# TensorE's part of an edge sort: a loop with a body of six groups in place of a written-out program

## The edit

Each of the four step functions takes a second argument k, a plain number congruent to g modulo 6, by which tiles and banks are chosen, while g may be an expression of the loop's register and is used in the semaphore targets. Groups 0 to 3 stay written out, groups 4 to 51 run in 8 rounds of a loop whose body holds six groups, and group 52 and the ends are written out again. The orders of the matmuls, the buffers and the other engines' programs are the same.

```diff
 SORTED = 3 * BLOCKS
 ALL_FIELDS = FIELDS * BLOCKS
 KINDS = 3
+FIRST_LOOPED = 4
 BEFORE = T - 1
 HALF_T = T // 2
 
             pe.wait_ge(s_h_kept, FILLS)
 
 
-            def count_base(g):
+            def count_base(g, k=None):
+                k, steady = (g, g >= 2) if k is None else (k, True)
                 pe.wait_ge(s_blk, g + 1)
-                if g >= 2:
+                if steady:
                     pe.wait_ge(s_base_kept, W_STEPS + g - 1)
                 for t in range(T):
-                    ins = pe.matmul(ps[:, g % 2, 0:BLOCKS], tri[:, :], blk_hot[g % KINDS][:, :, t], start=(t == 0), stop=(t == T - 1))
+                    ins = pe.matmul(ps[:, k % 2, 0:BLOCKS], tri[:, :], blk_hot[k % KINDS][:, :, t], start=(t == 0), stop=(t == T - 1))
                 ins.then_inc(s_base, 1)
 
-            def sum_ranks(g):
+            def sum_ranks(g, k=None):
+                k, steady = (g, g >= 2) if k is None else (k, True)
                 pe.wait_ge(s_scan, 2 * g + 2)
-                if g >= 2:
+                if steady:
                     pe.wait_ge(s_rank, g - 1)
                 for b in range(BLOCKS + BEFORE):
-                    ins = pe.matmul(ps[:, 6 + g % 2, 0:T], ident_bf, rank_parts[:, b, :], start=(b == 0), stop=(b == BLOCKS + BEFORE - 1))
+                    ins = pe.matmul(ps[:, 6 + k % 2, 0:T], ident_bf, rank_parts[:, b, :], start=(b == 0), stop=(b == BLOCKS + BEFORE - 1))
                 ins.then_inc(s_ranked, 1)
 
-            def fill_slots(g):
+            def fill_slots(g, k=None):
+                k, steady = (g, g >= 2) if k is None else (k, True)
                 pe.wait_ge(s_fld, g + 1)
                 pe.wait_ge(s_pos, 2 * g + 2)
                 pe.wait_ge(s_dpos, g + 1)
-                if g >= 2:
+                if steady:
                     pe.wait_ge(s_meta, 2 * g - 2)
-                of = field[g % 2]
+                of = field[k % 2]
                 for t in range(T):
-                    hot = pos_hot[g % 2][:, t, :]
-                    pe.matmul(ps[:, 2 + g % 2, 0:P], of[:, 0:P, t], hot, start=(t == 0), stop=False)
-                    ins = pe.matmul(ps[:, 2 + g % 2, P:2 * P], of[:, ALL_FIELDS - P:ALL_FIELDS, t], hot, start=False, stop=(t == T - 1))
+                    hot = pos_hot[k % 2][:, t, :]
+                    pe.matmul(ps[:, 2 + k % 2, 0:P], of[:, 0:P, t], hot, start=(t == 0), stop=False)
+                    ins = pe.matmul(ps[:, 2 + k % 2, P:2 * P], of[:, ALL_FIELDS - P:ALL_FIELDS, t], hot, start=False, stop=(t == T - 1))
                 ins.then_inc(s_perm, 1)
 
-            def turn_slots(g):
+            def turn_slots(g, k=None):
+                k, steady = (g, g >= 2) if k is None else (k, True)
 
                 pe.wait_ge(s_meta, 2 * g + 2)
-                if g >= 2:
+                if steady:
                     pe.wait_ge(s_rowc, g - 1)
-                pe.matmul(ps[:, 4 + g % 2, 0:SORTED], stage[:, 0, :], to_slot[:, :], start=True, stop=False)
-                pe.matmul(ps[:, 4 + g % 2, 2 * BLOCKS:SORTED], stage[:, 1, :], to_weight[:, :], start=False, stop=True).then_inc(s_rowt, 1)
+                pe.matmul(ps[:, 4 + k % 2, 0:SORTED], stage[:, 0, :], to_slot[:, :], start=True, stop=False)
+                pe.matmul(ps[:, 4 + k % 2, 2 * BLOCKS:SORTED], stage[:, 1, :], to_weight[:, :], start=False, stop=True).then_inc(s_rowt, 1)
 
             pe.wait_ge(s_const, 7)
+            def sort_group(g, k=None):
+                at = g if k is None else k
+                if k is not None or g + 1 < GROUPS:
+                    count_base(g + 1, None if k is None else at + 1)
+                sum_ranks(g, k)
+                if k is not None or g >= 1:
+                    fill_slots(g - 1, None if k is None else at - 1)
+                if k is not None or g >= 2:
+                    turn_slots(g - 2, None if k is None else at - 2)
+
+            BODY = 2 * KINDS
+            LOOPS = (GROUPS - 1 - FIRST_LOOPED) // BODY
             count_base(0)
-            for g in range(GROUPS):
-                if g + 1 < GROUPS:
-                    count_base(g + 1)
-                sum_ranks(g)
-                if g >= 1:
-                    fill_slots(g - 1)
-                if g >= 2:
-                    turn_slots(g - 2)
+            for g in range(FIRST_LOOPED):
+                sort_group(g)
+            with pe.Fori(0, LOOPS) as i:
+                for k in range(FIRST_LOOPED, FIRST_LOOPED + BODY):
+                    sort_group(BODY * i + k, k)
+            for g in range(FIRST_LOOPED + BODY * LOOPS, GROUPS):
+                sort_group(g)
             fill_slots(GROUPS - 1)
             turn_slots(GROUPS - 2)
             turn_slots(GROUPS - 1)
```

## The computation

```python
h = maximum(layernorm(x), 0)
# attention: score = h[src] @ a_src + h[dst] @ a_dst
edge_e  = exp(-leaky_relu(score, 0.2)) * edge_weight
h_prime = segment_sum(edge_e[:, None] * h[dst], src, 6250)
# three layers:
msg  = relu(x[src] + edge_attr)
aggr = segment_sum(msg, dst, 6250)
```

## The kernel as it stood

| what | value |
|---|---|
| device time, median of 3 runs | 4134.6 us (4131.91 to 4135.04) |
| the profiled execution: its time, its span | 4134.18 us, 4132.4 us |
| instructions | 151502 |
| busy: TensorE (PE) | 3881.8 us, 94% |
| busy: VectorE (DVE) | 3557.3 us, 86% |
| busy: ScalarE (ACT) | 3082.9 us, 75% |
| busy: GpSimd (POOL) | 2886.7 us, 70% |
| mean granted TensorE clock | 0.957 of full speed |

### Its profile

The page is one execution under the profiler, slowest core; times in us unless marked ns, Lnnn a source line. Parts: engine busy times, 40 slices in busy tenths (PEclk is TensorE's granted clock), DMA queues, the critical chain, the costliest instruction groups (busy, mean ns, idle before and its releaser), DMA issues.

```text
span 4132.4 us, 151502 instructions
## 1 busy us (share of the span) xinstructions
PE 3881.8 (94%) x50474; PEld 3750.6 (91%) x50475; DVE 3557.3 (86%) x6822; ACT 3082.9 (75%) x7853; POOL 2886.7 (70%) x2598
## 2 busy tenths in 40 slices
PE   3999997999999999969999999899999989999998
PEld 2899997999999999969999999689999968999996
DVE  7899985777777777768888889799999989999997
ACT  3899984677777777767677767678888867888886
POOL 2388884777777777766777777367777736777773
PEclk7888888999999999979999999999999999999999
DMA  9987889998889888869999999689999958999995
GB/s 142 254 269 257 281 276 337 233 255 250 247 249 248 250 248 247 249 197 305 306 318 318 311 314 327 194 285 317 318 306 319 313 182 270 318 316 317 313 319 184
DMA packets 710002, 1132.45 MB, mean 274 GB/s; under 512 B 157402, under 2 KB 535084, under 8 KB 709564
## 3 DMA queue, kind: packets, MB, share of 16 engines
q1 hardware_dynamic: 493068, 787.26, 56.9%
q10 hardware_dynamic: 133200, 176.14, 17.4%
q0 software_dynamic: 83552, 166.66, 12.7%
HBM read 883.83 MB, written 246.33 MB: 273 GB/s over the span
## 4 chain that ended last, share of the span: by engine, by line
PE 50%; POOL 23%; issue 10%; DMA 7%; DVE 5%; SPq 2%; ACT 1%; DVEq 0%; ACTq 0%; POOLq 0%; PEld 0%; PEldq 0%
POOL attr_by_slot L892 20%; PE ps L2028 16%; PE ps L2048 12%; PE ps L2072 6%; POOL unit_x L956 3%; PE ps L1879 3%; DMA src_row<-rows_by_group 3%; PE ps L1899 2%; PE ps L1900 2%; PE ps L2051 2%; DMA unit_x<-gin_rows,unit_src 2%; PE ps L1887 2%; DMA attr_by_slot<-late_attr,late_ridx 2%; PE ps L2119 2%; PE ps L1951 1%
## 5 line engine op out<-in xcount | busy, mean ns | idle before, releaser
L956 POOL DMA_INDIRECT unit_x<-gin_rows,unit_src x1449 | 1458.9, 1007 | 495.3 <-issue 351.0
L892 POOL DMA_INDIRECT attr_by_slot<-abuf,ridx x1020 | 1286.6, 1261 | 452.7 <-issue 308.6
L2028 PE MATMUL ps<-x_parts,src_turned 128*128 128x128 bf16 x15876 | 1136.1, 221 | 25.6 <-ACT ps L1173 22.0
L2028 PEld LDWEIGHTS ps<-x_parts,src_turned 128*128 128x128 fp8e4 x15876 | 948.2, 99 | 72.0 <-issue 29.2
L1173 ACT ACTIVATE ps<-sums 128x512 f32<-128x512 f32 x1512 | 825.6, 546 | 200.5 <-DVE all_split_msg L1690 73.2
L1080 ACT ACTIVATE val<-ps,val 128x128 f32<-128x128 f32 x2597 | 720.0, 376 | 180.8 <-DVE val L1527 180.8
L1683 DVE TENSOR_TENSOR dst_hot<-ps,dl_slot 128x896 fp32r<-128x896 f32 x756 | 816.5, 1080 | 0.1
L1951 PE MATMUL ps<-val,src_hot 128*128 128x129 f32 x5194 | 693.5, 283 | 0.8 <-DVE sums L1467 0.3
L2048 PE MATMUL ps<-all_split_msg,dst_hot 128*128 128x256 f32 x3528 | 648.7, 304 | 13.2 <-DVE all_split_msg L1690 13.0
L1181 ACT ACTIVATE all_split_msg<-ps 128x512 fp32r<-128x512 f32 x1008 | 544.0, 540 | 141.9 <-PE ps L2028 118.7
L1690 DVE SCALAR_TENSOR_TENSOR all_split_msg<-ps,all_split_msg 128x512 fp32r<-128x512 f32 x1008 | 608.1, 615 | 15.3 <-ACT all_split_msg L1181 11.5
(11 more groups left out here) (268 smaller groups left out, 5776.5 us busy)
## 6 DMA issues: line engine op xcount, KB each, us to landing
sums<-attr_by_slot SPq DMA_DIRECT2D x756, 448.0 KB
turned_hot<-rows_by_block ACTq DMA_DIRECT2D x392, 384.0 KB
attr_by_slot<-zeros SPq DMA_DIRECT2D x36, 3136.0 KB
unit_attr<-in_edge_attr SPq DMA_DIRECT2D x204, 448.0 KB
abuf<-in_edge_attr SPq DMA_DIRECT2D x68, 960.0 KB
src_turned<-src_hots SPq DMA_DIRECT2D x504, 112.0 KB
src_row<-rows_by_group SPq DMA_DIRECT2D x252, 112.0 KB
src_hots<-src_turned SPq DMA_DIRECT2D x252, 112.0 KB
```

The source lines that it names most:

```text
L892: pool.indirect_dma_start(out=attr_table, out_offset=bass.IndirectOffsetOnAxis(ap=ridx[:, g, t0 + t:t0 + t + 1], axis=0), in_=abuf[:, k % ...
L956: pool.indirect_dma_start(out=unit_x[:, half_place(k), t, :], out_offset=None, in_=gin_rows[n], in_offset=bass.IndirectOffsetOnAxis(ap=uni ...
L2028: ins = pe.matmul(ps[:, BANK[h], k * D:(k + 1) * D], src_turned[:, b * P:(b + 1) * P], x_parts[:, part, b, :], start=False, stop=(k == til ...
```

## Expected

The prediction took TensorE to bound the sorting, with the attention behind it keeping TensorE fully busy. To 4134.6 us it added 7.7 us for register targets and about 1 us for jumps: 4143.6 us, range 4118 to 4176.

## Measured

Change in run time: +1.4%.

The changed kernel takes 4196.2 us (median of 7 runs, 4188.23 to 4202.97) against 4134.8 us before (8 runs beside them): +61.4 us, a ratio of 1.0143 between the means of the runs, with a 95% interval of 1.013 to 1.0156. Nearly all of it arises in the sorting. The last turn of the sorting (the last matmul of `turn_slots`) starts at 616.5 us before and at 677.5 us after, 61.0 us later; the spans of the two profiled executions differ by 64.1 us, so some 3 us of the difference between these two lie behind the sorting.

The account below looks back on a forecast made before the run.

Parts of the forecast that it names:

- What bounds the stage: Sorting: TensorE itself is the limit, busy 49.57 of 50 us, so gains or losses move the end nearly one to one.
- What is removed: Sorting: fetching written-out code costs little, q8 taking 1.0% of the DMA engines' time, so hardly anything to win.
- The jumps back: TensorE's sorting loop: eight jumps back add about 1 us together.
- The register targets: Sorting: four waits ahead of the slot products, unhidden, cost 0.2 us a group, 9.6 us, of which 7.7 us pass on.
- the rival that the prediction named: Sorting: the sequencer's lead also covers the four waits, so the time stays at 4134 us; chance within 0.2% 0.37.
- The clock: Sorting, granted clock 0.86: a shifted rhythm may catch more or less of that, some 20 us either way.

## Review

### Why the prediction was wrong

It forecast 4143.6 us within 4118 to 4176, and measured were 4196.2 us. Only the direction held.

The main cause, outright: TensorE keeps a loop's code in its instruction buffer only if the body is short enough, and the body of six groups (2,064 matmuls and loads, 132 KB) is too long. Each of the seven jumps back therefore waits for its code to come from memory, 5.2 to 5.8 us at the head of the body in six of the seven (2.8 us in the last), and in these six 1.9 to 3.6 us more a little later. With 24 groups in the body, and so one jump, the kernel was 7.3 us slower than the written-out one, with 12 groups and three jumps 28.0 us, with six groups and seven jumps 61.4 us. With the same seven jumps but a body cut to 101 KB by leaving out two thirds of the slot products, TensorE had no such idle time. During the sorting SyncE also writes zeros to memory, 3.1 MB at a time. With 24 of these fills moved behind the sorting, the stalls that came after the fills shrank to 2.2 to 2.8 us, so a good part of the wait is other transfers ahead of the fetch.

Point by point:

- **What bounds the stage.** The prediction said that TensorE is the limit of the sorting and that its loss reaches the end one to one. Right: the sorting ended 61.0 us later and the kernel took 61.4 us more.
- **What is removed.** It said that fetching the written-out code costs little, so that nothing is won. Nothing was won. But it took for granted that the loop no longer fetches; it does, at 0.16 MB a round, and the instruction packets rose from 110 to 123.
- **The jumps back.** It gave eight jumps about 1 us together. This step failed. There are seven taken jumps, and they cost 8.8 us each on the mean (61.4 / 7). The argument was that the attention's loop shows no idle time at its jumps. The reading was right and its transfer wrong: that body is 41 KB. With two of its blocks in the body (81 KB) it still had no idle time, TensorE being busy for 500 of 500 us; with three (122 KB) it stalled 5.1 us at a jump and the kernel took 102.2 us more for 14 jumps. A glance at the instruction queue during the attention, empty from 1000 to 1500 us, beside 1.06 MB in the sorting, would have told that a 41 KB body is kept, and the size of the new body could then have been asked about.
- **The register targets.** It gave them 0.2 us a group ahead of the slot products, 7.7 us in all, as the largest term. This term was mis-sized: with one jump left, all 48 groups still had their targets from the register, and the kernel was 7.3 us slower, of which 5.9 us are the pair of stalls. That leaves about 1.4 us, 0.03 us a group, which is within the measurement's noise. So the rival that the prediction named, that the sequencer's lead covers the waits, was right about the waits, and still the time did not stay at 4134 us.
- **The clock.** It allowed some 20 us either way for a shifted rhythm. TensorE's busy time in the sorting rose by 7.0 us (496.6 to 503.6), and the granted clock fell from 0.87 (150 to 600 us before) to 0.81 (150 to 670 us after). These 7.0 us came along with the stalls: together with 54.8 us of added "issue" idle they make 61.8 us, close to the 61.0 us measured. Whether the clock fell because TensorE stood still before is not shown.

The Trainium skill bears on this in "Runtime: NRT & Kernel Launch", section "Instruction fetch mechanics". It says that TensorE's instruction memory is 128 KiB, 2,048 instructions, filled in blocks of 16 KiB, and that a taken branch whose target is outside what is held waits for a DMA. The trace agrees: one body of the sorting has 2,064 matmuls and loads, packets are 16.3 KB (1.06 MB by 65), a body of 101 KB stayed and that of 132 KB did not. The body of 122 KB did not stay either, though it lies under the page's 128 KiB (131 KB); waits and register instructions come on top of these sums, and what makes up the rest was not tried. The same section says of the window that it holds two blocks of 16 KiB and that there is no cache that profits from locality; for TensorE the runs differ, since bodies of 41, 81 and 101 KB ran round after round with no packet, and here the measurement decides.

### What to carry to other kernels

Before you turn a written-out program into a loop, count the body: matmuls and weight loads times 64 bytes (an estimate from 1.06 MB for 16,164 of them), waits on top. On TensorE, bodies of up to 101 KB jumped back for nothing here, and bodies of 122 KB or more cost 7 to 9 us a jump while DMA engines were busy. Where the body can't be made shorter, make it longer and jump seldom, or leave the code written out: straight code was fetched at 2.4 GB/s here (1.06 MB in 450 us), and TensorE was busy for 443.7 of these 450 us. And before carrying "this loop shows no idle time" from one loop to another, look at what carries it, here the queue of instruction packets.

### What the runs showed of the hardware that was not expected

- A loop over the register with a body of 81 KB causes no instruction packet and no idle time at its jumps, 500 us of 500 us busy; with 122 KB each round fetched about 10 packets of 16 KB (64 in some 6.5 rounds) and lost 7.3 us.
- A jump to code that had to be fetched gave two stalls in six jumps of seven: at the jump looked at closely, the second came after 41 matmuls and as many loads. With 24 of the 3.1 MB zero fills moved out of the sorting, the two were 5.25 and 2.72 us while the DMA engines' share was 0.90, and at a share of 0.15 only the first was left, with 2.23 us. That the second is the next 16 KB block not yet there was not tried by itself.
- Semaphore targets worked out from the loop's register, ten for each group of some 10 us, cost nothing measurable on TensorE.
